# An interaction tower on one core: first table in halves, low parts in pieces, layer 1 ahead of the dot products

### What is the reference?

```python
e = jnp.stack([tbl_0[ids[:, 0]], ..., tbl_25[ids[:, 25]]], axis=1)      # (2048, 26, 128)
sd = jnp.einsum('bfd,bd->bf', e, dense)
ss = jnp.einsum('bfd,bgd->bfg', e, e)
pairs = ss[:, iu, ju]                       # iu, ju = triu_indices(26, k=1)
z = jnp.concatenate([dense, sd, pairs], axis=1)
h = jnp.concatenate([z, dense], axis=1)
h = jnp.maximum(h @ W_top1 + b_top1, 0.0)   # 607 -> 512
h = jnp.maximum(h @ W_top2 + b_top2, 0.0)   # 512 -> 256
y = h @ W_top3                              # 256 -> 1
```

### What does the change do?

The ids come from the host once for each partition, instead of being broadcast by the DMA, and the first ones are loaded from ScalarE's queue. The first table is loaded and its high part made in two halves. Every table's low part is made in four pieces, each ahead of the one-hots of its part, and the lookups of the first pair wait for each piece. TensorE first does 24 transposes of the identity. VectorE sums the two dense parts of layer 1's weights after it has evicted the first chunk's dot products, instead of before the second pair's first one-hots. In the strings, rows are turned later, up to two units of a pair in the next, layer 1 of a pair's first chunk (`o`) begins ahead of the second chunk's dot products (`d`), and the last chunks' steps are ordered anew. `has_odd` replaces a test for the first pair, with the same units.

```diff
-FIRST = ("i0 s0 i1 s1 l0 c0 i2 s2 l1 c1 i3 s3 r0 l2 c2 i4 s4 r1 l3 c3 i5 s5 r2 l4 c4 s6 i6 r3 l5 c5 s7 i7 r4 "
-         "l6 c6 s8 i8 r5 l7 c7 s9 i9 r6 f l8 c8 s10 i10 l9 c9 s11 i11 r8 l10 c10 r9 j0 l11 c11 e0 e1 e2 e3 r10 j1 "
-         "e4 e5 g j2 e6 e7 r11 j3 j4 j5")
-SECOND = ("l0 q12 l1 q13 q14 d0 d1 d2 d3 d4 d5 d6 c0 d7 c1 o0 r0 o1 o2 r1 o3 r2 o4 "
-          "l2 c2 r3 i6 l3 c3 r4 i7 l4 c4 r5 i8 l5 c5 i9 l6 c6 r6 i10 l7 c7 r7 f l8 c8 r8 l9 c9 r9 l10 c10 r10 "
-          "j0 m0 g m1 e0 e1 r11 e2 e3 e4 e5 e6 e7 r12 m2 j1 m3 r13 j2 j3 m4 r14 j4 j5")
-LEAD = "l0 l1 r0 o0 o1 r1 d0 d1 d2 d3 d4 d5 d6 c0 d7 c1 r2 o2 r3 o3 o4 r4 "
-THIRD = (LEAD + "l2 c2 l3 c3 r5 i6 l4 c4 r6 i7 l5 c5 i8 r7 f l6 c6 i9 l7 c7 r8 i10 l8 c8 r9 l9 c9 l10 c10 r10 "
-         "j0 m0 g m1 r11 e0 e1 e2 e3 r12 e4 e5 e6 e7 r13 m2 j1 m3 r14 j2 j3 m4 j4 j5")
-LAST = (LEAD + "l2 c2 l3 c3 r5 i6 l4 c4 r6 i7 l5 c5 i8 r7 f l6 c6 i9 l7 c7 r8 i10 l8 c8 r9 l9 c9 r10 g l10 c10 r11 "
-        "m0 m1 r12 e0 e1 e2 e3 r13 e4 e5 e6 e7 r14")
-TAIL = "k2 d0 d1 d2 d3 d4 d5 d6 d7 k3 k4 o0 o1 o2 o3 o4 m0 m1 m2 m3 m4"
+FIRST = ("i0 a0 b0 i1 s1 l0 c0 i2 s2 r0 l1 c1 i3 s3 l2 c2 i4 s4 r1 l3 c3 i5 s5 r2 l4 c4 s6 i6 r3 l5 c5 s7 i7 l6 c6 s8 i8 "
+         "r4 l7 c7 s9 i9 r5 f l8 c8 s10 i10 r6 l9 c9 s11 i11 l10 c10 r8 j0 l11 c11 r9 e0 e1 e2 e3 r10 j1 "
+         "e4 e5 g j2 e6 e7 r11 j3 j4 j5")
+SECOND = ("l0 l1 q12 q13 o0 o1 o2 q14 o3 d0 d1 d2 d3 d4 d5 d6 c0 d7 c1 r0 o4 l2 c2 r1 i6 l3 c3 r2 "
+          "l4 c4 r3 i7 l5 c5 r4 i8 l6 c6 r5 l7 c7 i9 l8 c8 r6 i10 f l9 c9 r7 l10 c10 r8 "
+          "j0 m0 g m1 e0 e1 e2 e3 r9 e4 e5 e6 e7 r10 m2 j1 m3 j2 r11 m4 j3 r12 j4 j5")
+THIRD = ("l0 l1 q13 o0 q14 o1 d0 d1 d2 d3 d4 d5 d6 c0 d7 c1 r0 o2 o3 r1 o4 r2 "
+         "l2 c2 r3 i6 l3 c3 i7 l4 c4 r4 i8 l5 c5 r5 l6 c6 i9 r6 l7 c7 i10 f l8 c8 r7 l9 c9 r8 l10 c10 r9 "
+         "j0 m0 g m1 e0 e1 r10 e2 e3 e4 e5 e6 e7 r11 m2 j1 r12 m3 j2 j3 m4 r13 j4 j5")
+LAST = ("l0 l1 q14 o0 o1 r0 d0 d1 d2 d3 d4 d5 d6 c0 d7 c1 r1 o2 o3 r2 o4 r3 "
+        "l2 c2 l3 c3 r4 i6 l4 c4 r5 i7 l5 c5 i8 r6 l6 c6 i9 r7 f l7 c7 i10 l8 c8 r8 l9 c9 r9 g l10 c10 r10 "
+        "m0 m1 e0 e1 e2 e3 r11 e4 e5 e6 e7 r12")
+TAIL = "k2 q13 k3 q14 d0 d1 d2 d3 d4 d5 d6 d7 k4 o0 o1 o2 o3 o4 m0 m1 m2 m3 m4"
...
-                sp.dma_start(ids_bc[:, m % IDSLOTS, :], ids_t[m:m + 1, :].broadcast_to([P, BOTH])
-                             ).then_inc(ids_loaded[m % IDSLOTS], DMA)
+                sp.dma_start(ids_bc[:, m % IDSLOTS, :], ids_t[m]).then_inc(ids_loaded[m % IDSLOTS], DMA)
...
+            def load_first_table():
+                raw = raw_table(0)
+                src = tables[ONEHOT[0]].rearrange("(r c) d -> r (c d)", c=RPP)
+                for half in range(2):
+                    cs = slice(half * HALF, (half + 1) * HALF)
+                    loaded = table_loaded[0] if half else half_loaded
+                    sp.dma_start(raw[0:120, cs], src[0:120, cs]).then_inc(loaded, DMA)
+                    sp.dma_start(raw[120:TP, cs], src[120:TP, cs]).then_inc(loaded, DMA)
...
             load_idx(0)
-            for u in range(IDSLOTS):
+            load_first_table()
+            for u in range(1, IDSLOTS):
                 load_ids(u)
                 load_table(u)
...
+            def split_first_hi(half):
+
+                cs = slice(half * HALF, (half + 1) * HALF)
+                act.wait_ge(table_loaded[0] if half else half_loaded, 2 * DMA)
+                nc.scalar.activation(table_hi[0:TP, 0, cs], raw_table(0)[0:TP, cs], ACT.Copy
+                                     ).then_inc(hi_made if half else half_hi_made, 1)
...
+            act.dma_start(ids_bc[:, 0, :], ids_t[0]).then_inc(ids_loaded[0], DMA)
...
-            def split_lo(u):
-                dve.wait_ge(hi_made, u + 1)
-                nc.vector.tensor_tensor(table_lo[0:TP, u, :], raw_table(u)[0:TP],
-                                        table_hi[0:TP, u, :].bitcast(fp32), ALU.subtract).then_inc(lo_made, 1)
+            def split_lo(u, part):
+
+                if u:
+                    dve.wait_ge(hi_made, u + 1)
+                else:
+                    dve.wait_ge(half_hi_made if part < PARTS // 2 else hi_made, 1)
+                cs = slice(part * PROWS * D, (part + 1) * PROWS * D)
+                nc.vector.tensor_tensor(table_lo[0:TP, u, cs], raw_table(u)[0:TP, cs],
+                                        table_hi[0:TP, u, cs].bitcast(fp32), ALU.subtract).then_inc(lo_made, 1)
...
             for u in range(NO + 1):
-                split_lo(u)
                 for part in range(PARTS):
+                    split_lo(u, part)
                     make_part(u, part)
-            dve.wait_ge(weights_loaded, WEIGHT_DMAS * DMA)
-            nc.vector.tensor_tensor(w1_sb[:, ZC, :], w1_sb[:, ZC, :], w1_dense2, ALU.add).then_inc(w1_summed, 1)
...
                 dots_to_sbuf(n)
-                if 0 < j < NPAIR - 1:
+                if j == 0:
+                    dve.wait_ge(weights_loaded, WEIGHT_DMAS * DMA)
+                    nc.vector.tensor_tensor(w1_sb[:, ZC, :], w1_sb[:, ZC, :], w1_dense2, ALU.add
+                                            ).then_inc(w1_summed, 1)
+                elif j < NPAIR - 1:
                     layer3(n - 1)
...
-                if j == 0:
+                if m == 0:
+                    pe.wait_ge(half_hi_made, 1)
+                elif j == 0:
                     pe.wait_ge(hi_made, u + 1)
-                    pe.wait_ge(lo_made, u + 1)
...
+                    if m == 0 and part == PARTS // 2:
+                        pe.wait_ge(hi_made, 1)
+                    if j == 0:
+                        pe.wait_ge(lo_made, PARTS * u + part + 1)
...
+            pe.wait_ge(ident_made, 1)
+            for i in range(WARM):
+                last = nc.tensor.transpose(mlp_ps[:, i % 2, 0:P], ident[:], ident[:])
+            last.then_inc(warmed, 1)
```

More of the change, by code:

```diff
@@ L55 @@
 LAYER2 = 4
-FIRST = ("i0 s0 i1 s1 l0 c0 i2 s2 l1 c1 i3 s3 r0 l2 c2 i4 s4 r1 l3 c3 i5 s5 r2 l4 c4 s6 i6 r3 l5 c5 s7 i7 r4 "
-         "l6 c6 s8 i8 r5 l7 c7 s9 i9 r6 f l8 c8 s10 i10 l9 c9 s11 i11 r8 l10 c10 r9 j0 l11 c11 e0 e1 e2 e3 r10 j1 "
+HALF = RPP * D // 2
+WARM = 24
+FIRST = ("i0 a0 b0 i1 s1 l0 c0 i2 s2 r0 l1 c1 i3 s3 l2 c2 i4 s4 r1 l3 c3 i5 s5 r2 l4 c4 s6 i6 r3 l5 c5 s7 i7 l6 c6 s8 i8 "
+         "r4 l7 c7 s9 i9 r5 f l8 c8 s10 i10 r6 l9 c9 s11 i11 l10 c10 r8 j0 l11 c11 r9 e0 e1 e2 e3 r10 j1 "
          "e4 e5 g j2 e6 e7 r11 j3 j4 j5")
-SECOND = ("l0 q12 l1 q13 q14 d0 d1 d2 d3 d4 d5 d6 c0 d7 c1 o0 r0 o1 o2 r1 o3 r2 o4 "
-          "l2 c2 r3 i6 l3 c3 r4 i7 l4 c4 r5 i8 l5 c5 i9 l6 c6 r6 i10 l7 c7 r7 f l8 c8 r8 l9 c9 r9 l10 c10 r10 "
-          "j0 m0 g m1 e0 e1 r11 e2 e3 e4 e5 e6 e7 r12 m2 j1 m3 r13 j2 j3 m4 r14 j4 j5")
-LEAD = "l0 l1 r0 o0 o1 r1 d0 d1 d2 d3 d4 d5 d6 c0 d7 c1 r2 o2 r3 o3 o4 r4 "
-THIRD = (LEAD + "l2 c2 l3 c3 r5 i6 l4 c4 r6 i7 l5 c5 i8 r7 f l6 c6 i9 l7 c7 r8 i10 l8 c8 r9 l9 c9 l10 c10 r10 "
-         "j0 m0 g m1 r11 e0 e1 e2 e3 r12 e4 e5 e6 e7 r13 m2 j1 m3 r14 j2 j3 m4 j4 j5")
-LAST = (LEAD + "l2 c2 l3 c3 r5 i6 l4 c4 r6 i7 l5 c5 i8 r7 f l6 c6 i9 l7 c7 r8 i10 l8 c8 r9 l9 c9 r10 g l10 c10 r11 "
-        "m0 m1 r12 e0 e1 e2 e3 r13 e4 e5 e6 e7 r14")
-TAIL = "k2 d0 d1 d2 d3 d4 d5 d6 d7 k3 k4 o0 o1 o2 o3 o4 m0 m1 m2 m3 m4"
+SECOND = ("l0 l1 q12 q13 o0 o1 o2 q14 o3 d0 d1 d2 d3 d4 d5 d6 c0 d7 c1 r0 o4 l2 c2 r1 i6 l3 c3 r2 "
[8 more added lines that the diff above has]
+TAIL = "k2 q13 k3 q14 d0 d1 d2 d3 d4 d5 d6 d7 k4 o0 o1 o2 o3 o4 m0 m1 m2 m3 m4"
 ORDER = [FIRST, SECOND, THIRD, LAST, TAIL]
@@ L86, in looked, with has_odd @@
     return sum(LOOKUPS[:j])
+def has_odd(j):
+    return LOOKUPS[j] == NO
 def unit_no(j, u):
-    return UNITS * j - (j > 0) + u - (j == 0 and u > ALONE)
+    return UNITS * j - sum(not has_odd(i) for i in range(j)) + u - (not has_odd(j) and u > ALONE)
 def pair(row):
@@ L178, in dlrm_tower @@
         ident_made = sem("ident_made")
+        warmed = sem("warmed")
+        half_loaded = sem("half_loaded")
+        half_hi_made = sem("half_hi_made")
         hi_made = sem("hi_made")
@@ L265, in load_table @@
                 if u >= RAWS:
-                    sp.wait_ge(lo_made, u - RAWS + 1)
+                    sp.wait_ge(lo_made, PARTS * (u - RAWS + 1))
                 if u == 4:
@@ L313, in _ @@
                 load_ids(looked(1) + u)
-            sp.wait_ge(lo_made, RAWS)
+            sp.wait_ge(lo_made, PARTS * RAWS)
             for c in range(ZC):
@@ L330, in _ @@
                     make_z(n - 1)
-                    for u in range(NO - 2, NO):
+                    for u in range(NO - 2, LOOKUPS[j]):
                         load_ids(looked(j) + u)
@@ L355, in _ @@
             for j, u in itertools.product(range(NPAIR), range(UNITS)):
-                if j == 0 and u == ALONE:
+                if u == ALONE and not has_odd(j):
                     continue
@@ L425, in _ @@
                         shift_ids(looked(j + 1) + x)
+                    if kind in "ab":
+                        split_first_hi("ab".index(kind))
```

(14 more changed lines are left out.)

### What does the profiler show before the change?

How to read it: one execution, slowest core, us unless ns; L and a number is a source line. 1 busy time by engine, 2 the same in 40 slices (tenths; PEclk the granted TensorE clock), 3 DMA queues, 4 the chain that set the end, 5 groups by cost and what they waited for, 6 DMA issues and landing times.

```text
span 357.1 us, 8260 instructions
## 1 busy us (share of the span) xinstructions
PE 335.2 (94%) x3388; PEld 286.4 (80%) x3388; DVE 206.6 (58%) x486; ACT 204.0 (57%) x267; POOL 241.8 (68%) x242
## 2 busy tenths in 40 slices
PE   0799999697999999999999999999999999999996
PEld 0677777586988888888998888898898888898885
DVE  0889898565328874628328886527427787145111
ACT  3378897484736575763663664872572666664111
POOL 6777777777777777777777777777777777720000
PEclk9999999999999999999999999999999999999999
DMA  6999729536355225254247243246236321124400
GB/s 154 241 261 250 194 61 269 148 93 164 76 143 138 65 69 132 55 127 124 53 108 183 75 105 84 68 95 155 59 83 177 100 64 48 51 51 121 113 24 1
DMA packets 46342, 40.93 MB, mean 115 GB/s; under 512 B 29039, under 2 KB 40423, under 8 KB 46306
## 3 DMA queue, kind: packets, MB, share of 16 engines
q1 hardware_dynamic: 38754, 24.94, 27.4%
q0 software_dynamic: 7552, 15.48, 17.3%
HBM read 34.64 MB, written 5.76 MB: 113 GB/s over the span
## 4 chain that ended last, share of the span: by engine, by line
PE 77%; POOL 8%; DMA 5%; issue 4%; DVE 3%; SPq 2%; ACT 1%; DVEq 0%
PE oh_ps L538 34%; PE dot_ps L556 15%; PE mlp_ps L574 15%; POOL rows L367 8%; PE mlp_ps L583 7%; PE tr_ps L522 7%; DMA rows<-tbl_dram,idx_sb 3%; DVE onehot L462 2%; DMA b_sb<-b_top_dram 2%; ACT feat L391 1%; DMA idx_sb<-idx_dram 0%; SPq L320 0%; SPq L316 0%; SPq L319 0%; DVE h L481 0%
## 5 line engine op out<-in xcount | busy, mean ns | idle before, releaser
L367 POOL DMA_INDIRECT rows<-tbl_dram,idx_sb x236 | 241.3, 1023 | 73.3 <-issue 70.7
L462 DVE TENSOR_SCALAR onehot<-ids_bc 125x512 fp32r<-125x512 int16 x360 | 142.4, 448 | 33.2 <-PE oh_ps L538 19.1
L538 PE MATMUL oh_ps<-onehot,table_hi 125*128 125x512 f32 x360 | 115.5, 402 | 12.0 <-DVE onehot L462 11.9
L538 PE MATMUL oh_ps<-onehot,table_lo 125*128 125x512 f32 x360 | 111.7, 392 | 0.0
L399 ACT ACTIVATE feat<-oh_ps 128x512 f32<-128x512 f32 x45 | 54.7, 1217 | 62.8 <-PE oh_ps L538 61.7
L391 ACT ACTIVATE feat<-tr_ps 128x512 f32<-128x512 f32 x59 | 73.0, 1241 | 26.3 <-PE tr_ps L522 25.8
L538 PEld LDWEIGHTS oh_ps<-onehot,table_hi 125*128 125x128 f32 x360 | 65.6, 190 | 24.4 <-issue 12.8
L538 PEld LDWEIGHTS oh_ps<-onehot,table_lo 125*128 125x128 f32 x360 | 68.1, 189 | 14.8
L556 PE MATMUL dot_ps<-feat 128*54 128x52 f32 x2048 | 57.8, 214 | 5.7 <-ACT feat L391 1.8
L556 PEld LDWEIGHTS dot_ps<-feat 128*54 128x54 f32 x2048 | 54.5, 130 | 10.1 <-issue 6.1
L471 DVE COPY dots<-dot_ps 54x416 f32<-54x416 f32 x56 | 33.2, 594 | 36.2 <-PE dot_ps L556 34.9
(11 more groups left out here) (24 smaller groups left out, 65.4 us busy)
## 6 DMA issues: line engine op xcount, KB each, us to landing
ids_bc<-ids_t_dram SPq DMA_DIRECT2D x45, 128.0 KB, 3.9
dots_scratch<-dots SPq DMA_DIRECT2D x28, 175.5 KB
rows<-tbl_dram,idx_sb POOLq DMA_INDIRECT x236
dots<-tbl_dram SPq DMA_DIRECT2D x6, 480.0 KB
w_sb<-tbl_dram SPq DMA_DIRECT2D x3, 480.0 KB
zt<-dots_scratch SPq DMA_DIRECT2D x12, 117.0 KB
dense_sb<-dense_f_dram SPq DMA_DIRECT2D x8, 128.0 KB, 2.6
zt<-tbl_dram SPq DMA_DIRECT2D x2, 480.0 KB
```

The lines of the kernel that those rows point to most:

```text
L367: nc.gpsimd.indirect_dma_start(rows[:, i % RING, k, t, :], None, tables[f], bass.IndirectOffsetOnAxis(ap=idx_sb[:, j % 2, x:x + 1], axis=0 ...
L462: last = nc.vector.tensor_scalar(onehot_part(m, part)[:, c, :], ids_bc[0:TP, m % IDSLOTS, :], float(part * PROWS + c), None, ALU.is_equal)
L538: last = nc.tensor.matmul(oh_ps[:, m % 2, :], table[0:TP, u, row * D:(row + 1) * D], onehot_part(m, part)[:, c, :], start=(table is table_ ...
```

### How fast was the old version?

| | before |
|---|---|
| median time | 361.9 us (3 runs) |
| time of the profiled execution | 359.05 us |
| its span | 357.1 us |
| TensorE (PE) busy | 335.2 us, 94% |
| VectorE (DVE) busy | 206.6 us, 58% |
| ScalarE (ACT) busy | 204.0 us, 57% |
| GpSimd (POOL) busy | 241.8 us, 68% |
| PE busy in 0 to 10 us, 10 to 20 | 0.00, 8.99 us |
| PE busy in 20 to 40, 40 to 60 | 18.79, 19.23 us |
| DVE busy in 20 to 40, 40 to 60 | 18.89, 19.20 us |
| PE busy in 60 to 80, 80 to 90 | 16.51, 8.16 us |
| PE busy in 90 to 150 | 60.00 us |
| PE busy in 175 to 320 | 145.00 us |

### Faster or slower?

The edit cost 0.74% of the run time.

| | before | after |
|---|---|---|
| median time | 361.8 us (20 runs) | 364.35 us (20 runs) |
| ratio, 95% interval | | 1.0074 [1.0054, 1.0094] |
| profiled execution, its span | 359.05, 357.1 us | 364.73, 362.9 us |
| first lookup's first matmul | 11.01 us | 6.50 us |
| first chunk's dot products begin | 65.05 us | 65.25 us |

The change makes the kernel 0.7% slower. The forecast was 359.5 us, in 355.5 to 363.0. The profiled execution of before was one of its quickest (359.05 against the median of 361.8), so the two spans lie 5.8 us apart and the medians 2.6. Two slow executions of the change (396.02 and 396.98 us) and one of the kernel before (1923.96 us) are left out of the ratio.

The account below looks back on a forecast made before the run. TensorE was taken to bound the kernel from about 90 to 354 us, leaving gains before 90. Terms -1.7 - 1.8 + 2.5 gave -1.0 us; with hopes for start and store, it said 359.5 against 361.9 us, range 355.5 to 363.0.

Parts of the forecast that it names:

- a store that might be quicker: Products' store after the first dot products, starting at 75.72 us: possibly quicker, one of two reasons for saying 359.5 us.
- the cost of this place: First chunk's layer 1 ahead of the second chunk's dot products: path longer by about 2.5 us, even with 1.84 us saved.
- the start: Before the dot products: first matmul 3.5 us earlier, at about 7.5 us; some 1.7 us remain when dot products begin.
- The wait for the products: Layer 1's new place: products land 13.5 us after the dot products' end, so layer 1 must wait some 4.5 us.
- The four pieces: Low-part subtraction on VectorE in the first twelve lookups: four pieces add 0.15 us a table, 1.8 us in all.
- The rival in which they cost twice the estimate: Part of the strongest way to slower (366 us): subtraction's pieces cost VectorE twice the estimate; slower by over 1% 0.10.
- The weights' sum: First chunk's dot products: moving the sum behind VectorE's evictions takes off 1.8 us of TensorE's wait.
- The prediction's way to slower: Pieces cost twice the estimate, products' wait lasts 7 us, last layer 1 waits too: 366 us; slower by over 1% 0.10.

### Why was the prediction wrong?

The forecast was 2.4 us faster, and the kernel became 2.6 us slower (364.35 against 361.8 us, ratio 1.0074 [1.0054, 1.0094]). The sum itself gave 1.0 us faster; the other 1.4 us were put on a start that might give more and a store that might be quicker, and neither came. The main cause is the new place of the first chunk's layer 1: TensorE waits 5.44 us there for products that are still on their way through DRAM, and works at half rate behind the wait. With that layer 1 put back behind the dot products, and all else of the change kept, the kernel took 359.4 us, 5.0 less than the change; that place alone, put into the kernel before, cost 4.4 us (366.52 against 362.09). So the steps that failed are the cost of this place, 2.5 us in the sum, and the start, 1.7 us in the sum and nothing in the trace.

**The wait for the products: seen, mis-sized.** The prediction put their landing 13.5 us after the dot products' end, the wait at 4.5 us and the cost at 2.5 us net. The landing came 14.2 us after the end (73.38 to 87.57 us) and the wait was 5.44. From the end of the first dot products to the end of the second took 18.2 us before, and 24.8 us after without the four steps of layer 1 that moved in (31.7 less 6.92, what four steps take at full rate in the chain of waits): 6.6 us more. Of that 3.6 is the new wait less the 1.84 us wait that went (5.44 - 1.84), and 2.5 the rate (7.95 against 5.43 us for 24 matmuls); 0.5 is spread over small differences. The wait is one for the products: the weights' sum, for which layer 1 waits too, had ended 12.8 us before layer 1 began.

**The rate behind the wait: not in the sum.** The prediction priced a wait by its length alone. After 5.44 us of idling the granted clock was 0.79 over 80 to 90 us and 0.87 over 90 to 100, where before it was 1.00, and 24 matmuls took 7.95 us. With 40 transposes of no use put into the wait they took 5.43 us at a granted clock of 1.00. The Trainium skill says in "TensorE: Matmul & The Clock Gate", section "What's actually happening": "the default state is throttled, and activity releases the throttle", with 1.2 and 2.4 GHz as the two levels. The trace agrees: the granted clock is 0.50 from 87.5 to 92 us and 1.00 from 93 us on, and behind the wait at 16 us a lookup's pairs of matmuls start every 0.85 us and later every 0.46. In the median the fill gave back 0.7 us only, which is within the noise, so 2.5 us is what the profiled execution shows, not a measured share of the time.

**The start: the gain was there and was lost again.** The prediction expected the first matmul at about 7.5 us, 3.5 earlier, and 1.7 us left of it when the dot products begin, VectorE's four pieces per table having taken the rest. The first matmul came at 6.50 us, 4.5 earlier, and nothing was left: 65.25 against 65.05 us. The step that failed is that the prediction priced VectorE and never placed the first turn of rows. The change turns rows later almost everywhere, but the very first unit one lookup earlier, ahead of the second lookup. The chain of waits of the changed kernel shows its last gather:

```profile
7.25 8.72 DMA rows<-tbl_dram,idx_sb
15.97 0.04 issue
16.02 1.11 PE tr_ps L562 x4
```

It was issued at 7.25 us and landed 8.72 us later, while the tables were loading (DMA share 1.01 over 10 to 20 us). TensorE stood 5.24 us for it, and then ran at half rate; VectorE, which sets the pace of these lookups, stood 4.22 us because TensorE freed no places for one-hots. With that one turn moved behind the second lookup the dot products began at 61.55 us, 3.5 before those of the kernel before, and the kernel took 361.54 us, 2.8 less. The Trainium skill, "DMA: Bandwidth & Descriptors", section "SWDGE vs HWDGE vs iDMA", says that GpSimd's DMAs and those of the other engines go through different queues of the same DMA engines, which take the queues in turns. The long landing beside the table loads fits, but no run took the tables away.

**The four pieces: about as estimated.** VectorE does pace these lookups, as the prediction had it: it is busy all of the 20 us from 40 to 60. A table's pieces and one-hots take it 4.13 us (from 33.63 to 37.76), where its whole subtraction and the one-hots took 4.04 before (31.65 to 35.69): 0.1 us more, where 0.15 was estimated. The rival in which they cost twice the estimate did not come about.

**The weights' sum: right for the traces.** With this sum behind VectorE's evictions of the first dot products, no longer ahead of them, the prediction took 1.8 us off TensorE's wait there; the first dot products took 8.1 us instead of 9.9. In another execution of the old order that wait was 4.2 us, so this part of the change may be worth more than one profile shows.

**The tail.** The prediction's way to slower was a wait of the last layer 1, one step fewer standing ahead of it. From the first layer 2 to the end the change took 257.4 us instead of 255.7, and 1.27 of that is a new wait, but elsewhere: the last unit is turned one step ahead of the dot products that need it, and they wait 1.27 us for its eviction. With that turn one step earlier the kernel without the misplaced layer 1 went from 359.4 to 358.12 us.

With the first turn and layer 1 both put back the kernel took 358.02 us, ratio to before 0.9908 [0.9871, 0.9945]: the other parts of the change are worth 0.9%, 3.7 us, where the prediction had 3.5 for the start and the weights' sum. That these agree is in part luck, as the loss in the tail is among them. The two savings do not add up in full (2.8 and 5.0 alone, 6.3 together); in the profiled execution a late table and late ids then held the start, and the dot products began at 63.64 us. Open is how much of the change's time the half rate makes up.

### What carries over to other kernels?

Before a step moves ahead, add up the work between its operand's producer and its new place, and set it against the operand's whole way: here 9 us of work against 14.2 us through DRAM. Place every step that moved, not only those the change is named after; one turn of rows that moved the other way cost 2.8 us. And look at the work behind a wait of TensorE too, which a trace can show at half rate; here that was 2.5 us in the trace, but the median fell by 0.7 us only, within its noise, when the wait was filled.

### What did the runs show of the hardware?

Keeping TensorE at work in its wait for the products, with transposes that nobody reads, held its granted clock at 1.00 and brought 24 matmuls from 7.95 to 5.43 us; behind the 24 transposes that the change put at the start, the first lookup's pairs of matmuls start every 0.46 us from 7.42 us on, where before they started every 0.85 us at first (no run took these transposes away). The granted clock reads 1.00 over 11 to 14 us in that kernel, so there the spacing of the matmuls shows the lower rate and the clock's record does not.

A short idle may or may not lower the clock: behind the same two waits of 0.93 and 1.31 us, 256 matmuls of dot products took 8.59 us in one execution (granted clock 0.50 from 85 to 88 us) and 7.19 in another (1.00 throughout), of kernels that differ in the tail alone.

A gather of single rows took 8.72 us to land while the DMA engines were full.
